# A two-batch decoder kernel: the layer phase in an uneven order of its two batches

### What is the reference?

```python
for l in range(6):                      # x: (16, 128, 128)
    residual = x
    h = _layernorm(x, gamma[l], beta[l])
    q, k, v = split(h @ w_qkv[l], 3, axis=-1)
    q = softmax(q, axis=1)              # over the tokens
    k = softmax(k, axis=2)              # over the features
    context = einsum('bic,bjc->bij', k, v)
    out = einsum('bic,bij->bjc', q, context)
    x = out @ w_out[l] + b_out[l] + residual
x = _layernorm(x_in + x)
x = _layernorm(x + cross_block(ctx_1024, x))    # self attention, cross attention, FFN
x = _layernorm(x + expert(x))
```

### What does the change do?

TensorE, VectorE, ScalarE and GpSimd take the layer phase in a new order, written as one loop over layers in place of the half steps: batch 1 no longer runs half a layer behind batch 0, but its transpose (`features(1, l)`) comes right behind batch 0's transpose of the keys (`keys(0, l)`) and ahead of batch 0's key-value product (`mix(0, l)`); batch 1's outcome comes behind batch 0's next transpose. The bias product (`residual`) moves to other places in TensorE's list, and `b_outc` and `pick` have 128 rows in place of 6, the rows beyond six being zero (one more memset on GpSimd). TensorE waits for a weight load once, at batch 0's transpose, in place of behind every transpose. The fills of half step 1 are gone; six stay in the first layer. The final x_first product becomes a function of its own (`first_again`).

```diff
@@ -82,9 +82,9 @@
     m.w_outc = sb("w_outc", [P, DEPTH, P])
     m.center = sb("center", [P, DEPTH])
     m.b_out = sb("b_out", [DEPTH, P])
-    m.b_outc = sb("b_outc", [DEPTH, P])
+    m.b_outc = sb("b_outc", [P, P])
     m.b_mean = sb("b_mean", [DEPTH, 1])
-    m.pick = sb("pick", [DEPTH, DEPTH, P])
+    m.pick = sb("pick", [P, DEPTH, P])
     m.w_att = sb("w_att", [P, 8, P])
     m.w1 = sb("w1", [P, 2, FC * P])
     m.w2 = sb("w2", [P, 2, FC, P])
@@ -202,20 +202,6 @@
 T_SELF, T_CROSS, T_FFN, T_MOE = range(4)
 
 
-def half_steps():
-
-
-
-
-    steps = []
-    for k in range(2 * DEPTH + 2):
-        first = (k % 2, k // 2)
-        second = ((k - 1) % 2, (k - 1) // 2) if 1 <= k <= 2 * DEPTH else None
-        steps.append((k, first, second))
-    return steps
-
-
-
 CONTEXT_T, CONTEXT_K, CONTEXT_V = 2, 3, 4
 
 
@@ -253,6 +239,7 @@
     pool.wait_ge(s.pick_set, 1)
     pool.affine_select(out=m.pick[:, :, :], in_=m.pick[:, :, :], compare_op=ALU.not_equal, fill=1.0, base=0,
                        pattern=[[-1, DEPTH], [0, P]], channel_multiplier=1).then_inc(s.pick_set, 1)
+    pool.memset(m.b_outc[:, :], 0.0).then_inc(s.b_outc_set, 1)
     pool.wait_ge(s.half_set, 1)
 
     def identity_half():
@@ -311,31 +298,39 @@
     for b in range(B):
 
         pool.tensor_scalar(m.x_first[b][:, :], m.xin[:, b, :], m.mv[b][:, 0:1], None, ALU.subtract).then_inc(s.first_ready, 1)
-    centred_weights(0)
-    for k, first, second in half_steps():
-        if k % 2 and k // 2 + 1 < DEPTH:
-            centred_weights(k // 2 + 1)
-        if first[1]:
-            power(*first)
+    def context_part(k):
+
         for b in range(B):
             j = k - (2 * CONTEXT_K + 1 + b)
             if 0 <= j < HS:
                 context_heads(b, j)
             if j == HS:
                 context_values(b)
-        if k < 4:
-            value_columns(k // 2, k % 2)
-        if k == 4:
+
+    centred_weights(0)
+    for l in range(DEPTH):
+        if l:
+            power(0, l)
+        context_part(2 * l)
+        if l < 2:
+            value_columns(l, 0)
+        if l == 2:
             identity_half()
-        if k == 5:
-            causal_mask()
-        if k == 4:
             pool.wait_ge(s.own_in, 16)
             pool.tensor_scalar(m.bq_scaled[:, :], m.col[:, C_BQ:C_BQ + 2], SCALE, None, ALU.mult).then_inc(s.bq_scaled_set, 1)
-        if k == 2 * DEPTH - 1:
-            pool.tensor_tensor(m.shift[:, 0, :], m.row[:, R_BT, :], m.row[:, 4 + R_BO, :], ALU.add).then_inc(s.shift_set, 1)
-        if k == 2 * DEPTH:
-            pool.tensor_tensor(m.shift[:, 1, :], m.row[:, 4 + R_BT, :], m.row[:, R_B2, :], ALU.add).then_inc(s.shift_set, 1)
+        if l:
+            power(1, l)
+            centred_weights(l)
+        context_part(2 * l + 1)
+        if l < 2:
+            value_columns(l, 1)
+        if l == 2:
+            causal_mask()
+    pool.tensor_tensor(m.shift[:, 0, :], m.row[:, R_BT, :], m.row[:, 4 + R_BO, :], ALU.add).then_inc(s.shift_set, 1)
+    power(0, DEPTH)
+    power(1, DEPTH)
+    context_part(2 * DEPTH)
+    pool.tensor_tensor(m.shift[:, 1, :], m.row[:, 4 + R_BT, :], m.row[:, R_B2, :], ALU.add).then_inc(s.shift_set, 1)
 
     for b in range(B):
 
@@ -474,31 +469,42 @@
     dve.bn_stats(m.x_stats[1][:, 0:6], m.xin[:, 1, :]).then_inc(s.x_stats_done[1], 1)
     dve.wait_ge(s.x_stats_done[1], 1)
     dve.bn_aggr(m.mv[1][:, :], m.x_stats[1][:, :]).then_inc(s.x_aggr_done, 1)
-    for k, first, second in half_steps():
-        if second:
-            kmax(*second)
-        if first[1]:
-            moments(*first)
-        if second:
-            qmax(*second)
-        if first[1]:
-            variance(*first)
-        if second:
-            values(*second)
-        if first == (1, DEPTH):
-            project_keys(0)
-            project_values(0)
-        if second:
-            queries_reciprocal(*second)
-            keys_reciprocal(*second)
-        if first[1]:
-            norm(*first)
-        if first[1] < DEPTH:
-            features(*first)
-        if k == 0:
-            norm(1, 0)
-        if second:
-            weighted_queries(*second)
+    features(0, 0)
+    norm(1, 0)
+    for l in range(DEPTH):
+        if l:
+            moments(0, l)
+            variance(0, l)
+            queries_reciprocal(1, l - 1)
+            keys_reciprocal(1, l - 1)
+            norm(0, l)
+            weighted_queries(1, l - 1)
+            features(0, l)
+            moments(1, l)
+            variance(1, l)
+        kmax(0, l)
+        qmax(0, l)
+        values(0, l)
+        if l:
+            norm(1, l)
+        keys_reciprocal(0, l)
+        queries_reciprocal(0, l)
+        features(1, l)
+        weighted_queries(0, l)
+        kmax(1, l)
+        qmax(1, l)
+        values(1, l)
+    moments(0, DEPTH)
+    variance(0, DEPTH)
+    queries_reciprocal(1, DEPTH - 1)
+    keys_reciprocal(1, DEPTH - 1)
+    norm(0, DEPTH)
+    weighted_queries(1, DEPTH - 1)
+    moments(1, DEPTH)
+    variance(1, DEPTH)
+    project_keys(0)
+    project_values(0)
+    norm(1, DEPTH)
 
     def norm_moments(b, n, src):
 
@@ -689,23 +695,32 @@
     act.wait_ge(s.w_first_in, 16)
     weight_centers(0)
     act.wait_ge(s.b_out_in, 16)
-    act.activation(m.b_outc[:, :], m.b_out[:, :], ACT.Copy, scale=-1.0 / P, accum_out=m.b_mean[:, :]).then_inc(s.b_moments, 1)
+    act.wait_ge(s.b_outc_set, 1)
+    act.activation(m.b_outc[0:DEPTH, :], m.b_out[:, :], ACT.Copy, scale=-1.0 / P, accum_out=m.b_mean[:, :]).then_inc(s.b_moments, 1)
     act.wait_ge(s.b_moments, 1)
-    act.activation(m.b_outc[:, :], m.b_out[:, :], ACT.Identity, bias=m.b_mean[:, :]).then_inc(s.b_outc_set, 1)
-    for k, first, second in half_steps():
-        if second:
-            keys_exponential(*second)
-            queries_exponential(*second)
-            keys(*second)
-            scaled_weights(*second)
-            mix(*second)
-        context(*first)
-        if k == 1:
-            act.wait_ge(s.w_second_in, 16)
-            weight_centers(1)
-        if k % 2 == 0 and 2 <= k < 2 * DEPTH - 2:
-            act.wait_ge(s.w_third_in if k == 2 else s.w_layers_in, 16)
-            weight_centers(k // 2 + 1)
+    act.activation(m.b_outc[0:DEPTH, :], m.b_out[:, :], ACT.Identity, bias=m.b_mean[:, :]).then_inc(s.b_outc_set, 1)
+    def next_weight_centers(l):
+
+        act.wait_ge((s.w_second_in, s.w_third_in)[l - 1] if l < 3 else s.w_layers_in, 16)
+        weight_centers(l)
+
+    for l in range(DEPTH):
+        keys_exponential(0, l)
+        queries_exponential(0, l)
+        keys(0, l)
+        scaled_weights(0, l)
+        context(1, l)
+        mix(0, l)
+        if l == 0:
+            next_weight_centers(1)
+        keys_exponential(1, l)
+        queries_exponential(1, l)
+        keys(1, l)
+        scaled_weights(1, l)
+        mix(1, l)
+        context(0, l + 1)
+        if 1 <= l < DEPTH - 1:
+            next_weight_centers(l + 1)
 
     def features(b, t, norm=None):
 
@@ -823,8 +838,9 @@
 
     def features(b, l):
         pe.wait_ge(s.xn_ready[b], l + 1)
+        if b == 0 and l <= 3:
+            pe.wait_ge((s.w_first_in, s.w_second_in, s.w_third_in, s.w_layers_in)[l], 16)
         transpose(b, 1, m.xn[b][:, :], s.T_done[b])
-        pe.wait_ge((s.w_first_in, s.w_second_in, s.w_third_in)[l] if l < 3 else s.w_layers_in, 16)
 
     def project_keys(b, l):
         pe.wait_ge(s.hT_ready[b], l + 1)
@@ -848,11 +864,13 @@
 
         if l == 0:
             pe.wait_ge(s.first_ready, b + 1)
-            pe.wait_ge(s.b_outc_set, 1)
+            pe.wait_ge(s.b_outc_set, 2)
             pe.wait_ge(s.pick_set, 2)
-        if l in (0, DEPTH - 1):
-            pe.matmul(tile(b, 0), m.ident[:, :], m.x_first[b][:, :], start=l == 0, stop=False, skip_group_check=True)
+            pe.matmul(tile(b, 0), m.ident[:, :], m.x_first[b][:, :], start=True, stop=False, skip_group_check=True)
         pe.matmul(tile(b, 0), m.pick[:, l, :], m.b_outc[:, :], start=False, stop=False, skip_group_check=True)
+
+    def first_again(b):
+        pe.matmul(tile(b, 0), m.ident[:, :], m.x_first[b][:, :], start=False, stop=False, skip_group_check=True)
 
     def keys(b, l):
         pe.wait_ge(s.ek_ready[b], l + 1)
@@ -902,39 +920,41 @@
         multiply(b, 2, m.w_att[:, A_K, :], m.xT[b][:, :], s.aK_done)
         multiply(b, 3, m.xT[b][:, :], m.w_att[:, A_V, :], s.aV_done)
 
-    for k, first, second in half_steps()[:-1]:
-        attend = first[1] == DEPTH
-        if second:
-            keys(*second)
-        context(*first)
-        keep_warm(first[0], 3, 0)
-        if second:
-            residual(*second)
-            mix(*second)
-        if attend:
-            attention_features(first[0], SELF)
+    for l in range(DEPTH):
+        features(0, l)
+        if l:
+            outcome(1, l - 1)
         else:
-            features(*first)
-        if k == 0:
-            keep_warm(first[0], 3, 2)
-            keep_warm(first[0], 3, 4)
-        if second:
-            queries(*second)
```

(45 more changed lines are left out.)

### What does the profiler show before the change?

The page is one execution under the profiler, slowest core; times in us unless marked ns, Lnnn a source line. Parts: engine busy times, 40 slices in busy tenths (PEclk is TensorE's granted clock), DMA queues, the critical chain, the costliest instruction groups (busy, mean ns, idle before and its releaser), DMA issues.

```text
span 103.4 us, 1955 instructions; the slowest of 8 cores (102.4 to 103.4 us)
## 1 busy us (share of the span) xinstructions
PE 84.8 (82%) x641; PEld 61.5 (59%) x641; DVE 60.5 (59%) x210; ACT 62.4 (60%) x220; POOL 33.6 (33%) x89
## 2 busy tenths in 40 slices
PE   5998988898888988898999967977988789798810
PEld 3566766666676767575298344634735669496700
DVE  1174666667657766666658088269549707437572
ACT  2607664876657754663398289859869965363510
POOL 6563622563134513652500004102302302732600
PEclk9999999999999999999999999999999999999998
DMA  1488998810000000000000000000000000000001
GB/s 9 151 214 151 273 279 244 316 57 3 0 0 0 0 0 0 0 6 0 0 0 0 6 0 0 3 0 3 6 0 0 0 0 0 0 6 0 0 0 51
DMA packets 1894, 4.60 MB, mean 44 GB/s; under 512 B 214, under 2 KB 860, under 8 KB 1884
## 3 DMA queue, kind: packets, MB, share of 16 engines
q1 hardware_dynamic: 1728, 4.21, 15.4%
q10 hardware_dynamic: 156, 0.27, 0.7%
HBM read 4.34 MB, written 0.13 MB: 43 GB/s over the span
## 4 chain that ended last, share of the span: by engine, by line
PE 57%; DVE 21%; ACT 8%; issue 5%; POOL 3%; DMA 3%; DVEq 0%; POOLq 0%
PE psum L807 17%; PE psum L804 8%; ACT ek L633 5%; PE psum L855 5%; PE psum L1004 4%; DVE hT L418 4%; PE psum L812 4%; DVE nkmax L423 4%; PE psum L985 3%; DMA own<-in_own 3%; PE psum L991 3%; PE psum L1013 3%; POOL rstd L349 3%; PE psum L1048 3%; DVE stats L505 2%
## 5 line engine op out<-in xcount | busy, mean ns | idle before, releaser
L728 ACT ACTIVATE prob<-psum,negmax 128x128 f32<-128x128 f32 x64 | 17.3, 397 | 3.1 <-DVE negmax L520 2.9
L349 POOL TENSOR_TENSOR rstd<-mv,minus_half 128x1 f32<-128x1 f32 x9 | 5.0, 552 | 32.8 <-DVE mv L507 32.8
L520 DVE TENSOR_REDUCE negmax<-psum 128x4 f32<-128x512 f32 x16 | 10.4, 678 | 8.1 <-PE psum L985 7.0
L812 PE MATMUL psum<-fill 128*128 128x256 bf16 x67 | 11.3, 320 | 1.4 <-DVE fill L386 1.2
L275 POOL TENSOR_TENSOR rstd<-var,minus_half 128x1 f32<-128x1 f32 x12 | 6.6, 551 | 17.6 <-DVE var L403 17.6
L633 ACT ACTIVATE ek<-psum,nkmax 128x128 f32<-128x128 f32 x12 | 4.4, 367 | 11.8 <-DVE nkmax L423 11.8
L812 PEld LDWEIGHTS psum<-fill 128*128 128x128 bf16 x67 | 7.6, 115 | 4.3 <-DVE fill L386 1.2
L991 PE MATMUL psum<-ident,prob 128*128 128x128 f32 x64 | 9.6, 275 | 0.5 <-ACT prob L728 0.3
L418 DVE TENSOR_SCALAR hT<-psum,own 128x128 f32<-128x128 f32 x12 | 4.9, 410 | 5.7 <-PE psum L804 5.7
L807 PE MATMUL psum<-w_layer,hT 128*128 128x128 f32 x24 | 5.8, 322 | 2.8 <-DVE hT L418 2.8
L991 PEld LDWEIGHTS psum<-ident,prob 128*128 128x128 f32 x64 | 7.3, 142 | 1.2 <-ACT prob L728 1.2
(11 more groups left out here) (136 smaller groups left out, 198.6 us busy)
## 6 DMA issues: line engine op xcount, KB each, us to landing
w<-in_w SPq DMA_DIRECT2D x2, 512.0 KB, 14.3
row<-in_rows SPq DMA_DIRECT2D x1, 896.0 KB, 12.8
w_layer<-in_w_layer SPq DMA_DIRECT2D x1, 768.0 KB, 8.6
w_layer<-in_w_layer SPq DMA_DIRECT2D x2, 256.0 KB, 3.6
w_att<-in_w_att SPq DMA_DIRECT2D x1, 512.0 KB, 10.6
w_layer<-in_w_layer ACTq DMA_DIRECT2D x1, 256.0 KB, 3.5
context<-in_context SPq DMA_DIRECT2D x1, 128.0 KB, 3.9
out<-result SPq DMA_DIRECT2D x2, 64.0 KB, 1.6
```

Source lines behind the costliest of these rows:

```text
L349: pool.tensor_tensor(m.rstd2[b][:, :], m.mv[b][:, 1:2], m.minus_half[:, :], ALU.pow).then_inc(s.rstd2_done[b], 1)
L520: dve.tensor_reduce(m.negmax[b][:, HS * r:HS * r + HS], m.banks[b][:, r, :].rearrange("p (j n) -> p j n", j=HS), AX.X, ALU.max, negate=Tru ...
L728: last = act.activation(m.prob[b][:, h, :], m.banks[b][:, r, P * j:P * j + P], ACT.Exp, bias=m.negmax[b][:, h:h + 1])
L812: pe.matmul(m.banks[b][:, bank, 2 * P:], m.fill[:, 0:P], m.fill[:, 0:2 * P], start=True, stop=True)
```

### How fast was the old version?

| what | value |
|---|---|
| time, median of 3 | 105.15 us |
| the profiled execution: time, and span of its slowest core | 105.15 us, 103.4 us |
| granted TensorE clock, eight cores | 0.988 to 1.000 |
| busy: PE, DVE, ACT, POOL | 84.8, 60.5, 62.4, 33.6 us |
| TensorE busy in the stretch 25 to 30 us, 30 to 35 us | 4.55, 4.12 of 5 us |
| first transpose of the layer phase, first key-head product of attention (start) | 5.71, 49.01 us |

### Did it help?

The edit saved 2.8% of the run time.

The kernel after takes 102.18 us, before 105.12 us in the same comparison: a ratio of 0.9716, interval 0.9695 to 0.9738, 2.94 us less.

The account below looks back on a forecast made before the run. A loop of waits, no full engine, was taken to bound the layer phase; 1.0 us over five layers plus about 0.4 and 0.3 at its end made 1.7 us less, so 103.5 us, range 102.4 to 104.7.

Parts of the forecast that it names:

- a loop of waits: Layer phase: no engine is full; the chain between key transposes takes 3.36 us, 6.72 a layer of both batches.
- the end of the phase: End of layer phase: batch 0's outcome no longer waits for a half step's end (about 0.4), key heads gain about 0.3.
- The step that failed: the bias product: TensorE, layer phase: the 128-row bias product costs no more than its 0.41 us and is off the path.
- The layer: 1.0 us forecast over five layers: Layer phase: the new order takes about 6.5 us a layer, 0.2 less, so 1.0 us over five layers.
- its layout: Durations laid out in the new lists: outcome waits for batch 1's projections, moments for nkmax, nqmax, vT; about 6.5 us a layer.
- A reading that was off: Kernel before: transpose waits for the other batch's products though xn was nearly there; up to 0.8 us a layer is order.
- The way to the other side: Batch 1's late normed x makes its transpose block batch 0's key-value product; 0.25 us lost in six layers, about 106.6; slower 0.11.
- The dropped fills: TensorE: dropping them frees 0.4 us once, mostly in a wait.

### Why was the prediction right in its direction and too small?

**Main cause of the outcome.** The uneven order of the two batches brings about 2.1 to 2.2 of the 2.9 us, and the bias rows on 128 partitions bring the other 0.7 to 0.8. With the bias rows alone in the old order the kernel took 104.36 us (before: 105.1). With the bias product moved out of its place too it took 104.42 us, no better. The new order with 6 rows took 102.98 us, and with both 102.18 us.

**Why the order pays.** In the even order each batch's outcome stood right behind the other's key product, and outcome, moments, power, xn, transpose, hT and the next key product closed a ring that left 3.30 us a half step, 6.60 a layer, even with the bias out of the way. With that ring made longer, by nqmax ahead of the moments on VectorE, the half step took 3.64 us and the kernel 108.19 us. The uneven order places batch 1's transpose in the wait between batch 0's key transpose and its key-value product, and batch 1's outcome ahead of batch 0's key product: 6.26 us a layer, against 6.72 before. The order needs that one place: with batch 1's transpose behind the key-value product, all else the same, a layer takes 6.85 us and the kernel 105.58 us at its lowest, no better than before (median 105.08).

**Right: faster, and where.** The forecast, 103.5 us with a range of 102.4 to 104.7, was that a loop of waits and not a full engine sets the pace, that the layer phase gains, and that attention behind it only moves. Layers 0 to 5 gained 1.88 us, the end of the phase 1.03, and from the first head scores on both kernels take 54.4 us.

**The step that failed: the bias product.** The forecast said that the product on 128 rows costs no more than its 0.41 us and is off the path, and put the rows into the sum at nothing. The product costs 0.22 us in the chain where the 6-row one costs 0.41, and it is on the path of the new order. With 6 rows it stands in that path twice a layer, a layer takes 6.43 us in place of 6.26, and the kernel 102.98 in place of 102.18 us. The missing term is so 0.8 us, and 102.98 would have been inside the range.

**The layer: 1.0 us forecast over five layers, 1.88 measured.** With 6 rows the new order gains 0.95 us over them (33.40 to 32.45), and the rows add 0.93 (to 31.52). So the forecast sized the order itself rightly, in part by luck, since two steps of its layout were wrong in opposite directions. One is the bias product, which the 6-row kernel has on the path. The other made batch 0's moments wait on VectorE until nkmax, nqmax and vT of batch 1 were through. In the trace after they start at 29.40, 0.04 us behind the outcome's end. The three instructions last 0.29 us each but start 0.22 to 0.23 apart (28.68, 28.91, 29.13); laid end to end they would have been through at 29.55.

**A reading that was off.** The forecast took one batch's normed x in the kernel before as nearly ready while TensorE ran the other's bias and key-value product (0.41 and 0.42 us), and put up to 0.8 us a layer down to the order. xn was over at 29.35 and its transpose started at 29.52, so the list held it by little more than 0.1 us. With 128 rows alone the half step fell only from 3.36 to 3.31 us.

**Too small: the end of the phase, 0.7 us forecast, 1.03 measured.** From batch 0's last key transpose to its last outcome's end it is 2.74 us before (41.69 to 44.43) and 2.41 after (39.47 to 41.88), close to the 0.4 forecast. The first key heads then follow after 3.82 us before and 3.07 after, not 0.3 but 0.75 us sooner. In VectorE's list they stand behind batch 1's moments, and so behind batch 1's outcome, by some 0.5 us in both kernels (47.77 and 48.25 before, 44.45 and 44.95 after). That outcome ends 3.34 us behind batch 0's before and 2.57 after: here the uneven spacing itself pays. 0.05 us is lost again between the key heads and the scores.

**The way to the other side was real but not taken.** The forecast named a late xn of batch 1, which would block batch 0's key-value product. It is ready at 27.26, its transpose takes TensorE until 27.64, and ekT ends at 27.60: it fits with no room to spare (the product starts at 27.65). The clock did not fall either: the granted clock is 1.00 in every stretch of the layer phase, which is the 2.4 GHz level.

**What brought nothing.** With a wait for the weights behind every transpose again the kernel took 102.17 us. The dropped fills were not tried alone; from the first power to the first key transpose it is 3.66 us before and 3.76 after, so nothing is seen of them there, and what they cost batch 1 in the first layer stays open. The 2.1 us counted for the order include whatever they are worth.

### What carries over to other kernels?

When two independent streams share in-order engines, look for the step of the one that fits into a wait of the other, and shift the streams until it falls there; here an even spacing had no merit of its own. Before believing one chain of waits, look for rings with nearly the same length: the bias product's removal from a 3.36 us loop met one of 3.30 at once. To see whether an engine's list holds an instruction, compare its start with the end of its input, not with the lengths of what stands ahead. Put a changed operand shape into the sum as a term of its own. On an engine that overlaps successive instructions, as VectorE did here, lay a schedule out by the distance between starts and not by durations.

### What did the runs show of the hardware?

A product of 6 rows among products of 128 cost more than one padded to 128. Weight load and product of the kernel before, then of the old order with 128 rows, from the timelines (PEld is the weight load):

```profile
28.78 0.29 PEld L855 LDWEIGHTS psum<-b_outc,pick 6*128 6x128 f32 x2
28.78 0.48 PE L855 MATMUL psum<-b_outc,pick 6*128 6x128 f32 x2
```

```profile
28.37 0.30 PEld L857 LDWEIGHTS psum<-b_outc,pick 128*128 128x128 f32 x2
...
28.48 0.39 PE L857 MATMUL psum<-b_outc,pick 128*128 128x128 f32 x2
```

With 128 rows the weights are loaded from 28.37 on, while the product ahead (28.25 to 28.64) runs, and the product starts at 28.48. With 6 rows the load and the product show the same start, 28.78, near the end of the product ahead (28.85). The full product behind it pays as well: in the new order with 6 rows the next one takes 0.42 us in the chain, and with 128 rows 0.22. The loads themselves last as long (0.29 and 0.30 us).

The Trainium skill, page "TensorEngine Tiling (Array Packing)", section "Key Properties", says that changing the tiling mode drains the TensorE. The missing overlap on both sides of the 6-row product agrees with it; that the product runs in another mode is not itself seen in the profile. The Trainium skill, page "TensorE: Matmul & The Clock Gate", section "LDWEIGHTS (loading the stationary operand)", says that a load's time goes by its columns and not by its rows. The 0.29 and 0.30 us above agree.

On VectorE, instructions of 0.29 us each started 0.22 to 0.23 us apart (28.46, 28.68, 28.91 and 29.13 in the kernel after).
